# Output product ahead of the sum of squares on TensorE in every even slot

## The edit

Before, TensorE took the sum of squares first and the output product second in slots 0, 4 and 6, and the other way round in slot 2 (and in the late-input slot and in the last step). Now the output product comes first in all of them. No other engine's program is changed, and no instruction is added or taken away.

```diff
                     else:
-                        for stage in (out_project, sum_squares) if input_late or sl.k == 2 or sl.q0 >= LAST else (sum_squares, out_project):
-                            if stage is out_project or sl.k % 2 == 0:
-                                stage(sl.at(-1))
+                        out_project(sl.at(-1))
+                        if sl.k % 2 == 0:
+                            sum_squares(sl.at(-1))
```

## The program it belongs to

```python
proj = layernorm(x) @ in_proj_w.T
gate, xBC, dt = jnp.split(proj, [INTER, INTER + CONV_DIM], axis=-1)
xBC = silu(causal_conv4(xBC) + conv_b)
x, Bm, Cm = jnp.split(xBC, [INTER, INTER + NG * SS], axis=-1)
y = _ssd(x, Bm, Cm, D, dt, dt_bias)                # chunked scan
yg_g = (y * silu(gate)).reshape(Bsz, S, NG, GROUP)
rstd = rsqrt(mean(square(yg_g), axis=-1) + EPS)    # one value per token and group
out = (yg_g * rstd).reshape(Bsz, S, INTER) * norm_w
x = x_in + out @ out_proj_w.T
x = x + (layernorm(x) @ sign) * softplus(scale)
```

## Baseline

| what | before |
|---|---|
| median of 3 runs | 1645.9 us |
| the profiled execution's own time | 1646.42 us |
| its span | 1644.6 us |
| TensorE matmul busy | 1611.1 us (98%) |
| VectorE busy | 1372.5 us (83%) |
| ScalarE busy | 1189.9 us (72%) |
| GpSimd busy | 1060.1 us (64%) |
| granted TensorE clock, mean | 0.995 |
| chain that ended last, TensorE's share | 92% |

### Profiler output for the unedited kernel

One profiled execution on the slowest core, in us unless ns is written; L12 is line 12 of the kernel. 1 busy time (PEld: TensorE's weight loads), 2 busy tenths in 40 slices (PEclk: granted clock), 3 DMA queues, 4 the chain that ended last, 5 costly groups with the idle time before them and its releaser, 6 DMA issues.

```text
span 1644.6 us, 28739 instructions
## 1 busy us (share of the span) xinstructions
PE 1611.1 (98%) x9824; PEld 1281.9 (78%) x9824; DVE 1372.5 (83%) x1970; ACT 1189.9 (72%) x2343; POOL 1060.1 (64%) x1051
## 2 busy tenths in 40 slices
PE   6999999999999999999999999999999999999989
PEld 5777777787777878777787777878778787777767
DVE  6779696988969798795987969799796978969797
ACT  4676868677686867867677686877868777686863
POOL 3366675667667576674767667576675657667573
PEclk9999999999999999999999999999999999999989
DMA  4743423434333243433333233243433334342321
GB/s 136 206 129 109 134 87 106 135 105 136 96 121 120 93 136 98 135 116 124 136 105 131 100 114 125 94 131 102 137 115 97 114 104 142 109 137 86 127 78 39
DMA packets 105744, 191.09 MB, mean 116 GB/s; under 512 B 28673, under 2 KB 32129, under 8 KB 105345
## 3 DMA queue, kind: packets, MB, share of 16 engines
q1 hardware_dynamic: 105600, 189.26, 35.7%
HBM read 183.45 MB, written 5.77 MB: 115 GB/s over the span
## 4 chain that ended last, share of the span: by engine, by line
PE 92%; DVE 3%; ACT 2%; issue 2%; POOL 1%; DMA 0%; SPq 0%; DVEq 0%; ACTq 0%; POOLq 0%
PE proj_ps L465 47%; PE out_ps L465 21%; PE y_ps L594 8%; PE st_ps L607 6%; PE y_ps L599 5%; PE xT_ps L570 3%; PE xT_ps L557 1%; PE misc_ps L577 1%; DVE olo L1193 1%; ACT seg L795 0%; PE misc_ps L576 0%; POOL wlo L905 0%; DMA acc<-in_x 0%; ACT whi L712 0%; ACT ohi L811 0%
## 5 line engine op out<-in xcount | busy, mean ns | idle before, releaser
L905 POOL TENSOR_TENSOR wlo<-wraw,whi 128x512 fp32r<-128x512 f32 x288 | 369.3, 1298 | 208.2 <-ACT whi L712 205.6
L465 PE MATMUL proj_ps<-hThi,whi 128*128 128x512 f32 x1152 | 466.1, 405 | 4.5 <-DVE bc L1147 3.0
L465 PE MATMUL proj_ps<-hThi,wlo 128*128 128x512 f32 x1152 | 451.1, 392 | 0.0
L465 PE MATMUL proj_ps<-hTlo,whi 128*128 128x512 f32 x1152 | 449.8, 390 | 0.0
L795 ACT ACTIVATE seg<-seg,dtcs 128x128 f32<-128x128 f32 x1024 | 314.4, 391 | 60.0 <-POOL seg L937 59.8
L965 POOL TENSOR_TENSOR sq<-ysq 128x256 f32<-128x256 f32 x128 | 124.8, 975 | 296.8 <-ACT ysq L776 296.8
L1147 DVE SCALAR_TENSOR_TENSOR xs<-proj_ps,par,xs 128x511 f32<-128x511 f32 (+2 forms) x384 | 286.4, 746 | 13.7 <-ACT xs L741 4.6
L465 PEld LDWEIGHTS proj_ps<-hThi,whi 128*128 128x128 f32 x1152 | 217.0, 188 | 51.0 <-POOL wlo L905 5.7
L465 PEld LDWEIGHTS proj_ps<-hThi,wlo 128*128 128x128 f32 x1152 | 216.7, 188 | 48.1
L465 PEld LDWEIGHTS proj_ps<-hTlo,whi 128*128 128x128 f32 x1152 | 217.3, 189 | 41.9 <-issue 0.7
L465 PE MATMUL out_ps<-ohi,yhi 128*128 128x512 f32 x512 | 232.1, 453 | 0.4 <-issue 0.4
(11 more groups left out here) (182 smaller groups left out, 2819.9 us busy)
## 6 DMA issues: line engine op xcount, KB each, us to landing
wraw<-in_w SPq DMA_DIRECT2D x288, 256.0 KB, 2.9
csb<-cs_scratch SPq DMA_DIRECT2D x128, 512.0 KB, 4.2
oraw<-in_ow SPq DMA_DIRECT2D x122, 256.0 KB, 2.8
out<-acc SPq DMA_DIRECT2D x7, 256.0 KB, 2.0
xs<-in_ow SPq DMA_DIRECT2D x6, 256.0 KB, 3.8
acc<-in_x SPq DMA_DIRECT2D x4, 256.0 KB, 3.7
acc<-in_x SPq DMA_DIRECT2D x1, 1024.0 KB, 7.3
hT_scratch<-ohi SPq DMA_DIRECT2D x1, 1024.0 KB, 5.0
```

The lines of the kernel that those rows point to most:

```text
L465: last = pe.matmul(out, a(kt), m(kt), start=start and kt == 0 and i == 0, stop=stop and kt == n_k - 1 and i == 2)
L905: pool.tensor_tensor(wlo[:, j % RING], wraw[:, j % RING], whi[:, j % RING].bitcast(F32), ALU.subtract).then_inc(w_lo, 1)
```

## Measured

The kernel now needs 1.2% more time.

The kernel with the change takes 1665.7 us (median of 4 runs, 1664.55 to 1666.41), against 1646.0 us for the kernel before in the same comparison: a ratio of 1.0123, with a 95% interval of 1.0109 to 1.0136. The change costs 19.6 us.

The account below looks back on a forecast made before the run. The prediction took TensorE to bound the kernel, and added 14 steps times 2.0 us, 28 us, less a little if VectorE's delayed operations run shorter, to 1645.9 us: 1674 us, in a range of 1657 to 1681 us.

Parts of the forecast that it names:

- The step that TensorE bounds the kernel, so that only a new wait can move the time: On TensorE, busy 98% of the span with unchanged work: time moves only if the new order makes or ends a wait.
- The step that slots 0 and 4 cost nothing, as VectorE gets there late by its own work: In slots 0 and 4, VectorE reaches the mean square late anyway, so nothing was expected from the swap.
- The step that the mean square of slot 6 moves by 2.7 us: In slot 6 on VectorE: the mean square moves from 459.01 to about 461.7, behind the output product, 2.7 us later.
- The step that VectorE's fixed order makes the gate product late: On VectorE after slot 6's mean square: in-order work moves the gate product's end from 461.36 to about 464.1.
- The step that the gate product's end, and with it ScalarE's copy of y, moves by as much, so that ScalarE loses 2.0 us: At ScalarE's copy of y, at 462.07 before: it starts about 2.0 us later, behind the gate product ending about 464.1.
- The step that there is no slack from ScalarE to TensorE: From ScalarE's copy through weight split and GpSimd's low part to the next step's projection: 2.0 us reaches TensorE once per step.
- The rival, that ScalarE or GpSimd takes up the delay before the weight split, as their table loads or decays were waiting: Before the weight split, ScalarE or GpSimd absorbs the 2.0 us; time stays at 1646 us (within 0.2%: 8%).

## Looking back

### Why the prediction was right, and which term was too large

**The main cause.** A step has eight slots, 0 to 7, and the 19.6 us come from slot 6 alone, through VectorE's fixed order. There the sum of squares, now behind the output product, arrives 2.78 us later, and VectorE waits 4.28 us for it instead of 1.52 us before it turns to the scan's result. ScalarE therefore copies y 1.38 us later, its packed queue passes that on to the weight split, and the first projection of the next step that needs the new weights starts 1.36 us late. It waits about 1.2 us for the low weights, 14 times, 16.2 us in all, against one such wait of 0.5 us before. With slot 6 alone changed the kernel took 1665.7 us, as with the whole change; with slot 6 alone put back it took 1647.4 us.

**The step that TensorE bounds the kernel, so that only a new wait can move the time: right.** TensorE was busy for 1611.1 us before and 1614.0 us after, while the span grew by 20.0 us.

**The step that slots 0 and 4 cost nothing, as VectorE gets there late by its own work: right.** With only these two slots changed VectorE waited for the sum of squares 17 times, as before (24.4 us against 23.8 us), and the ratio was 1.0006, with an interval of 0.9997 to 1.0016. In the changed kernel it has small new waits there (0.58 us and 0.48 us around one step). They come only together with the change of slot 6, and cost nothing: with slot 6 alone changed they are absent, and the time is the same.

**The step that the mean square of slot 6 moves by 2.7 us: right.** It moved by 2.78 us.

**The step that VectorE's fixed order makes the gate product late: right as a mechanism.** With TensorE's new order kept, and only the mean square of slot 6 moved behind the gate product on VectorE, the kernel took 1647.2 us. The delay of the mean square itself, and of what hangs on it, cost 1.1 us by the medians, and the interval includes no cost at all.

**The step that the gate product's end, and with it ScalarE's copy of y, moves by as much, so that ScalarE loses 2.0 us: the term that was too large.** The copy of y, which stands behind the mean square and the gate product, was 1.38 us late. Two things stand between the mean square and the copy. One is slack, which the prediction had counted: y was complete at 461.36 and ScalarE, busy till then, took it up at 462.07, 0.71 us later. The other was missed but for a remark: two of VectorE's operations had run long before, because they overlapped with GpSimd, and no longer did when they were moved. The decay argument shrank from 0.69 to 0.17 us and the gate product from 0.91 to 0.69 us, 0.74 us together. 2.78 less about 0.7 is 2.06 at the gate product, and less 0.71 of slack is about 1.35 at ScalarE. The sum with the measured size, 14 times 1.36 us, is 19.0 us, and 1646 + 19 = 1665 us, against 1665.7 us measured. With 2.0 us it was 28 us and 1674 us. The steps themselves agree: from the mean square of slot 6 to that of the next step took 97.54 us before and 98.96 us after, 1.42 us more.

**The step that there is no slack from ScalarE to TensorE: right.** The delay was 1.38 us at the copy of y, 1.38 us at the low weights and 1.36 us at the projection. And when ScalarE split that one weight tile ahead of its SiLU, with everything else as in the changed kernel, VectorE and ScalarE were just as late, and the time was 1648.5 us.

**The rival, that ScalarE or GpSimd takes up the delay before the weight split, as their table loads or decays were waiting: wrong.** Behind the copy of y nothing was taken up. What was taken up lies ahead of it, and most of a smaller delay went there. With the sum of squares in the middle of the output product the mean square was 1.40 us late, the copy of y only 0.13 us, and the time 1648.4 us (ratio 1.0008, 0.9999 to 1.0018). So the loss is not in proportion to the delay. Of 1.40 us at the mean square 1.27 us were absorbed ahead of the copy, and of 2.78 us 1.40 us; what remained was paid once per step. Other delays were not measured.

**What stays open:** 1 to 2 us. All the variants that avoid the wait lie 1.1 to 2.4 us above the kernel before, and for all but one, the earlier weight split, the interval includes no difference. In slots 0 and 4 the stretch from the state product to the next slot's transposes took 6.77 us before and 6.81 us after on the chain that ended last, which may be part of it where these slots are changed; that was not isolated. With the sum of squares in the middle of the output product, 14 times the 0.13 us at the copy is 1.8 us, an estimate that would be all of its 1.7 us.

### What to carry to other kernels

A reordering on the engine that is always busy cost little there in this kernel (2.9 us of busy time, all told); look for who waits for the part that moved later, and what stands behind that wait in the other engine's fixed order, for that is what becomes late. Subtract the slack at each hand-over along the way: in this kernel the even slots in which VectorE comes late anyway were safe for the swap, and the one in which it already sat idle for the result was not. A consumer that needs a late small result is best placed behind the work that does not need it, as moving the mean square behind the gate product took away all but 1.1 us of the loss.

### What the runs showed of the hardware

In this kernel one small operation of VectorE took about four times as long where it ran beside GpSimd. These rows of the kernel before (the timeline of slot 6 into 7) show the overlap:

```profile
458.71 1.09 POOL L937 TENSOR_SCALAR_AFFINE_SELECT seg<-csb 128x1024 f32<-128x1024 f32 x1 [2.06 <-PE y_ps L599]
...
459.12 0.69 DVE L1204 TENSOR_TENSOR dend<-csb,dtcs 128x8 f32<-128x8 f32 x1
459.74 0.68 DVE L1160 TENSOR_TENSOR xs<-y_ps,xs 128x512 f32<-128x512 f32 x1
459.76 1.04 POOL L946 TENSOR_TENSOR xs<-xs,par 128x512 f32<-128x512 f32 x1
...
469.93 0.69 DVE L1160 TENSOR_TENSOR xs<-y_ps,xs 128x512 f32<-128x512 f32 x1 [1.51 <-PE y_ps L599]
```

The decay argument, 8 elements a partition, took 0.69 us and ended at 459.81, as GpSimd's mask did (459.80). After the change GpSimd was idle when it began, and it took 0.17 us. With the sum of squares in the middle of the output product it ran into GpSimd's product with D (459.37 to 460.42) and ended at 460.44, after 0.32 us. The gate product, begun at 460.45 while that product ran till 460.80, took 0.91 us instead of 0.69 us. The addition between them, which reads one operand from PSUM, took 0.68 us beside GpSimd (at 459.74) and 0.69 us at 469.93, where GpSimd was idle.

The Trainium skill, page "SBUF — State Buffer", section "Who interferes with whom", says that a VectorE instruction with two SBUF inputs contends with a GpSimd instruction that reads SBUF, that the port pair they share is an exclusive lock, and that the order of issue decides which of the two blocks. The decay argument's end times agree with that in both runs: it ended with the GpSimd instruction that was ahead of it. The gate product agrees roughly: held from 460.45 to 460.80 and then 0.69 us long it would have ended at 461.49, and it ended at 461.36.
